# A graph network on one core: 36 edge steps gathered from x itself, edge features loaded later, last chunks stored in pieces

**Profiler page.** The page is one execution under the profiler, slowest core; times in us unless marked ns, Lnnn a source line. Parts: engine busy times, 40 slices in busy tenths (PEclk is TensorE's granted clock), DMA queues, the critical chain, the costliest instruction groups (busy, mean ns, idle before and its releaser), DMA issues.

```text
span 3285.1 us, 23912 instructions
## 1 busy us (share of the span) xinstructions
PE 2501.2 (76%) x6216; PEld 1181.5 (36%) x6216; DVE 1456.1 (44%) x3424; ACT 185.8 (6%) x422; POOL 2390.9 (73%) x2530
## 2 busy tenths in 40 slices
PE   7666666666664878788887888688888888888877
PEld 5322222222221633333333333264334443434435
DVE  2655555555555633343333333323333343333337
ACT  1000000000000600000000000010000000000005
POOL 4777777777776677777777777667777777777765
PEclk8888887888887999999999999899999999999989
DMA  7666666666665767677777777677777777777764
GB/s 246 212 223 225 231 228 227 234 232 216 214 217 186 233 239 240 240 251 240 244 240 250 245 240 240 215 254 245 246 251 245 251 252 250 251 252 249 245 206 152
DMA packets 266245, 768.45 MB, mean 234 GB/s; under 512 B 55443, under 2 KB 114942, under 8 KB 228862
## 3 DMA queue, kind: packets, MB, share of 16 engines
q0 software_dynamic: 121920, 334.13, 33.0%
q1 hardware_dynamic: 85342, 353.85, 28.0%
q10 hardware_dynamic: 58848, 78.93, 8.1%
HBM read 420.30 MB, written 346.40 MB: 233 GB/s over the span
## 4 chain that ended last, share of the span: by engine, by line
POOL 43%; PE 19%; DMA 18%; issue 16%; ACT 2%; DVE 2%; DVEq 0%; ACTq 0%; POOLq 0%
POOL gath L539 42%; DMA gath<-table,src_sb 17%; PE edge_ps L779 7%; PE edge_ps L777 3%; PE side_ps L699 3%; PE edge_ps L755 3%; PE edge_ps L699 2%; POOL gath L566 1%; ACT x_sb L650 1%; DMA gath<-runs,end_row 0%; DVE hist L406 0%; ACT gath L650 0%; DVE hist L371 0%; ACT hist L590 0%; PE edge_ps L790 0%
## 5 line engine op out<-in xcount | busy, mean ns | idle before, releaser
L539 POOL DMA_INDIRECT gath<-table,src_sb x2346 | 2219.8, 946 | 766.6 <-issue 687.2
L371 DVE SCALAR_TENSOR_TENSOR hist<-hist,lift,edge_ps 128x256 f32<-128x256 f32 x2346 | 1126.7, 480 | 1644.0 <-PE edge_ps L779 1168.1
L779 PE MATMUL edge_ps<-gath,ident 128*128 128x512 f32 x1564 | 857.3, 631 | 343.7 <-DMA gath<-table,src_sb 343.1
L777 PE MATMUL edge_ps<-w_e,he_sb 128*128 128x512 f32 x1564 | 814.0, 603 | 1.0 <-DVE hist L429 0.5
L755 PE MATMUL edge_ps<-gath,ident 128*128 128x512 f32 x782 | 509.9, 774 | 337.6 <-DMA gath<-table,src_sb 320.2
L779 PEld LDWEIGHTS edge_ps<-gath,ident 128*128 128x128 f32 x1564 | 287.2, 195 | 800.8 <-DMA gath<-table,src_sb 541.9
L777 PEld LDWEIGHTS edge_ps<-w_e,he_sb 128*128 128x128 f32 x1564 | 297.3, 196 | 347.8 <-issue 332.1
L755 PEld LDWEIGHTS edge_ps<-gath,ident 128*128 128x128 f32 x782 | 162.7, 239 | 626.9 <-issue 349.0
L609 ACT COPY hv_sb<-side_ps 128x256 f32<-128x256 f32 x147 | 54.7, 372 | 2877.4 <-PE edge_ps L779 1867.6
L566 POOL DMA_INDIRECT gath<-runs,end_row x147 | 151.1, 1028 | 49.0 <-issue 43.6
L707 PE MATMUL edge_ps<-dst_f,onehot 128*128 128x512 f32 x200 | 79.8, 524 | 12.8 <-DVE onehot L297 12.8
(11 more groups left out here) (126 smaller groups left out, 951.4 us busy)
## 6 DMA issues: line engine op xcount, KB each, us to landing
runs<-hist SPq DMA_DIRECT2D x291, 1024.0 KB, 5.2
he_sb<-in_he ACTq DMA_DIRECT2D x194, 256.0 KB, 2.9
gath<-table,src_sb POOLq DMA_INDIRECT x2346, 3.3
table<-hist SPq DMA_DIRECT2D x72, 256.0 KB, 3.4
back_T<-x1T ACTq DMA_DIRECT2D x98, 128.0 KB, 3.2
back_T<-in_xT ACTq DMA_DIRECT2D x49, 128.0 KB, 2.3
x_sb<-in_x SPq DMA_DIRECT2D x49, 128.0 KB, 4.7
back_T<-msgT ACTq DMA_DIRECT2D x49, 128.0 KB, 5.7
```

What stands on the lines that cost most here:

```text
L371: state = V.scalar_tensor_tensor(hist[:, s % H, :], hist[:, (s - 1) % H, :], lift[:, t:t + 1], edges, ALU.add, ALU.max)
L539: pool.indirect_dma_start(gath[:, s % G, :], None, tables[r], bass.IndirectOffsetOnAxis(src_sb[:, t:t + 1], 0)).then_inc(gathered[s % G // ...
L777: T.matmul(bank, he_sb[:, c % NHE, at:at + P], w_e[r - 1][:, :], start=True, stop=False)
L779: last = T.matmul(bank, ident[:, :], flat(gath[:, s % G:s % G + 2, :]), start=False, stop=True)
```

**Starting point.**

| what | value |
|---|---|
| median of 3 runs | 3288.48 us (3286.64 to 3290.74) |
| profiled execution, its own time | 3286.94 us |
| its span | 3285.1 us |
| POOL busy | 2390.9 us (73%) |
| PE busy | 2501.2 us (76%) |
| DVE busy | 1456.1 us (44%) |
| L539 edge gathers, x2346 | mean 946 ns, idle before them 766.6 us, of it issue 687.2 us |
| L707 matmuls of the picks, x200 | mean 524 ns |
| chain that ended last | POOL 43%, PE 19%, DMA 18%, issue 16% |
| DMA | 768.45 MB, mean 234 GB/s |

**Reference program.**

```python
# L0
theta_x = (x[dst] - x[src]) @ theta_w.T + theta_b
phi_x = x[src] @ phi_w.T + phi_b
out = segment_max(relu(theta_x + phi_x), dst)
x = layernorm(x + where(isfinite(out), out, 0))
# L1
hv = x @ W_in + b_in
for W, b in ((W_u0, b_u0), (W_u1, b_u1)):
    m = relu(concatenate([hv[src], edge_attr_64]) @ W + b)
    hv = where(has_in, segment_max(m, dst) + hv, hv)
x = layernorm(x + relu(hv @ W_ro + b_ro))
```

**Patch.** Three things are done.

1. The first 36 steps of round 0 (`RAW`) gather rows of x, not of the table, and start when the first 36 columns of `src` have landed. PE transposes each pair of gathered tiles, ACT copies them to `back_T`, and PE multiplies them by `w_diff` into the PSUM bank (`turn_raw`, `multiply_raw`). For that the transposed x is no longer kept in the gather ring: ACT's queue loads all of it into `hv_sb`, in 11 pieces, and `back` of round 0 reads it there and is not loaded again. The weight and bias stage moves from step 32 to step 64 (`LATE_TURN` 1 to 3), and the weight loads are issued after the raw steps.
2. `first_he`, the loads of a round's first four chunks of edge features (1 MB), is issued later: for round 1 after the table has been written, not before; for round 2 in the middle of the unit loop.
3. The last 3 chunks of a round are stored in pieces of two steps (before: the last chunk alone).

```diff
 SC = 8
+SMALL_CHUNKS = 3
 CHUNKS = -(-STEPS // SC)
...
 NONE, SPARE = SLOTS, SLOTS + 1
-XT_BUFS, ROW_BUFS, UNIT_BUFS = 12, 8, 4
+ROW_BUFS, UNIT_BUFS = 8, 4
+XT_FIRST, XT_UNITS = 4, 3
+RAW = G
 CONV, NEXT0, NEXT1, OUT = range(4)
-LATE_TURN = 1
+LATE_TURN = 3
 WEIGHTS_AT = (LATE_TURN + 1) * BODY
...
-        xT_ring = lambda u: slots(gath, 0, XT_BUFS, u)
+        xT_tiles = lambda u: hv_sb[:, unit(u)[0]:unit(u)[1], :]
+        xT_parts = [(u, u + 1) for u in range(XT_FIRST)]
+        xT_parts += [(u, min(u + XT_UNITS, NU)) for u in range(XT_FIRST, NU, XT_UNITS)]
+        raw_T = lambda n: back_T[:, n % 2 * 2:n % 2 * 2 + 2, :]
         rows = lambda u: slots(gath, 0, ROW_BUFS, u)
...
         staged = lambda u: slots(hist, 2 * UNIT_BUFS, UNIT_BUFS, u)
-        assert 2 * XT_BUFS <= G and 2 * (ROW_BUFS + UNIT_BUFS) <= G and 4 * UNIT_BUFS <= H
+        assert 2 * (ROW_BUFS + UNIT_BUFS) <= G and 4 * UNIT_BUFS <= H
...
         back_ps = side_ps[:, 0, 0:D]
+        raw_ps = lambda n: side_ps[:, n % 2, :]
         weights_ps = [edge_ps[:, BANKS, :], edge_ps[:, BANKS + 1, :], side_ps[:, 0, :]]
...
         weights_mult = sem("weights_mult")
-        xT_landed = [sem(f"xT_landed{b}") for b in range(XT_BUFS)]
+        xT_landed = [sem(f"xT_landed{b}") for b in range(len(xT_parts))]
+        first_src = sem("first_src")
+        raw_turned = sem("raw_turned")
+        raw_out = sem("raw_out")
         staged_written = [sem(f"staged_written{b}") for b in range(UNIT_BUFS)]
...
-        last_pieces = (STEPS - (CHUNKS - 1) * SC) // GS
+        def pieces(c):
+            lo, hi = c * SC, min((c + 1) * SC, STEPS)
+            step = GS if c >= CHUNKS - SMALL_CHUNKS else SC
+            return [(t, min(t + step, hi)) for t in range(lo, hi, step)]
         def stores(n):
-            return sum(last_pieces if m % CHUNKS == CHUNKS - 1 else 1 for m in range(n % NS, n + 1, NS))
+            return sum(len(pieces(m % CHUNKS)) for m in range(n % NS, n + 1, NS))
...
         edge_loads = [
-            (src_sb[:, :], a["src"]), (dst_i, a["dst"]),
+            (src_sb[:, RAW:], a["src"][:, RAW:]), (dst_i, a["dst"]),
             (next_i[0:P - 1, 0:1], a["dst"][1:P, 0:1]), (next_i[0:P - 1, 1:2], a["dst"][1:P, STEPS - 1:STEPS]),
...
         def first_feed(n):
-            return n if n <= 2 * TILES else 2 * n - 2 * TILES
+            return max(0, n - TILES) if n <= 2 * TILES else 2 * n - 3 * TILES
...
         def fed_tile(f):
-            return f if f < 2 * TILES else TILES + f // 2
+            return TILES + f if f < TILES else (3 * TILES + f) // 2
...
                     s = r * STRIDE + t
+                    if s == 0:
+                        for written, n in all_written(staged_written, 1):
+                            dve.wait_ge(written, n)
                     if r == 0 and t == WEIGHTS_AT:
...
         def _(sp):
+            sp.dma_start(src_sb[:, 0:RAW], a["src"][:, 0:RAW]).then_inc(first_src, 16)
             for to, of in conv_loads:
...
                     n = r * CHUNKS + c
-                    piece = GS if c == CHUNKS - 1 else SC
-                    for t in range(c * SC, min((c + 1) * SC, STEPS), piece):
+                    for t, end in pieces(c):
                         s = r * STRIDE + t
-                        sp.wait_ge(state_done, groups_to(s + piece - 1))
-                        sp.dma_start(runs_by_part[:, t:t + piece, :], hist[:, s % H:s % H + piece, :]
+                        sp.wait_ge(state_done, groups_to(r * STRIDE + end - 1))
+                        sp.dma_start(runs_by_part[:, t:end, :], hist[:, s % H:s % H + end - t, :]
                                      ).then_inc(stored[n % NS], 16)
...
                            allow_small_or_imprecise_dtypes=True).then_inc(consts_made, 1)
-            for u in range(NU):
-                lo, hi = unit(u)
-                if u >= XT_BUFS:
-                    pool.wait_ge(product, u - XT_BUFS + 1)
-                pool.dma_start(flat(xT_ring(u)), a["xT"][:, lo * D:hi * D]).then_inc(xT_landed[u % XT_BUFS], 16)
-
             def gather_edges(r):
...
                         pool.wait_ge(group_summed, groups_to(s - G))
-                    pool.indirect_dma_start(gath[:, s % G, :], None, tables[r],
+                    if s == RAW:
+                        pool.wait_ge(edges_loaded, 16 * len(edge_loads))
+                        for written, n in all_written(staged_written, 1):
+                            pool.wait_ge(written, n)
+                    pool.indirect_dma_start(gath[:, s % G, :], None, a["x"] if s < RAW else tables[r],
                                             bass.IndirectOffsetOnAxis(src_sb[:, t:t + 1], 0)
...
             for r in range(ROUNDS):
-                for written, n in all_written(staged_written, r + 1):
-                    pool.wait_ge(written, n)
                 if r == 0:
-                    pool.wait_ge(edges_loaded, 16 * len(edge_loads))
-                if r > 0:
+                    pool.wait_ge(first_src, 16)
+                else:
+                    for written, n in all_written(staged_written, r + 1):
+                        pool.wait_ge(written, n)
                     for written, n in all_written(turned_written, r):
...
                         act.wait_ge(back_product, fed_tile(f - 4) + 1)
-                    of = a["xT"] if r == 0 else (x1T, msgT)[s]
+                    of = (x1T, msgT)[s]
                     act.dma_start(back_T[:, f % 4, :], of[:, i * D:(i + 1) * D]).then_inc(back_loaded[f % 4], 16)
...
             def feed_edges(r):
-                load_back(r * TILES)
-                load_back(r * TILES + 1)
+                if r > 0:
+                    load_back(r * TILES)
+                    load_back(r * TILES + 1)
                 for i in range(TURNS):
...
                         keep_back(r * TILES + t)
-                        if t + 2 < TILES:
+                        if r > 0 and t + 2 < TILES:
                             load_back(r * TILES + t + 2)
...
+            for n, (first, end) in enumerate(xT_parts):
+                lo, hi = unit(first)[0], unit(end - 1)[1]
+                act.dma_start(flat(hv_sb[:, lo:hi, :]), a["xT"][:, lo * D:hi * D]).then_inc(xT_landed[n], 16)
             for u in range(NU):
                 stage(0, u)
+            for n in range(RAW // 2):
+                act.wait_ge(raw_turned, n + 1)
+                if n >= 2:
+                    act.wait_ge(group_summed, n - 1)
+                A.copy(flat(raw_T(n)), raw_ps(n)).then_inc(raw_out, 1)
             act.wait_ge(cleared, CLEARS)
...
             feed_edges(0)
-            first_he(1)
             for u in range(NU + 3):
...
                     stage(1, u - 3)
+            for written, n in all_written(staged_written, 2):
+                act.wait_ge(written, n)
+            first_he(1)
             for written, n in all_written(turned_written, 1):
...
             feed_edges(1)
-            first_he(2)
             for u in range(NU):
                 turn_out(1, u)
+                if u == NU // 2:
+                    first_he(2)
             for written, n in all_written(turned_written, 2):
...
                     pe.wait_ge(back_kept, n)
-                lefts = [back_T[:, f % 4, :] for f in feeds(n)]
+                lefts = [back_T[:, f % 4, :] for f in feeds(n)] if r > 0 else [hv_sb[:, n, :]]
                 linear(back_ps, lefts, ((w_theta,), (w_in_n1,), (w_in_ro, w_ro))[r],
...
+            def turn_raw(n):
+                pe.wait_ge(gathered[n], 2 * 16)
+                if n >= 2:
+                    pe.wait_ge(raw_out, n - 1)
+                for k in range(2):
+                    for h in range(KH):
+                        last = T.transpose(raw_ps(n)[:, k * D + h * P:k * D + (h + 1) * P],
+                                           gath[:, 2 * n + k, h * P:(h + 1) * P], ident[:, :])
+                last.then_inc(raw_turned, 1)
+
+            def multiply_raw(n):
+                if n + 1 < RAW // 2:
+                    turn_raw(n + 1)
+                pe.wait_ge(raw_out, n + 1)
+                for k in range(2):
+                    last = linear(edge_bank(0, 2 * n)[:, k * D:(k + 1) * D], [raw_T(n)[:, k, :]], [w_diff])
+                return last
+
             def first_rows():
+                turn_raw(0)
                 for g in range(GROUPS):
...
                     for t in range(g * GS, (g + 1) * GS, 2):
-                        pe.wait_ge(gathered[t % G // 2], 2 * 16 * pairs_in_slot(t))
-                        last = T.matmul(edge_bank(0, t), ident[:, :], flat(gath[:, t % G:t % G + 2, :]),
-                                        start=True, stop=True)
+                        if t < RAW:
+                            last = multiply_raw(t // 2)
+                        else:
+                            pe.wait_ge(gathered[t % G // 2], 2 * 16 * pairs_in_slot(t))
+                            last = T.matmul(edge_bank(0, t), ident[:, :], flat(gath[:, t % G:t % G + 2, :]),
```

(7 more changed lines are left out.)

**Effect.** Run time went down by 1.1%.

| kernel | time, median | ratio to before, 95% interval |
|---|---|---|
| before | 3288.16 us (4 runs, 3286.64 to 3290.74) | |
| after | 3251.16 us (4 runs, 3248.66 to 3252.20) | 0.9886 [0.9874, 0.9899] |

The account below looks back on a forecast made before the run. The node table, then POOL, were taken to bound the start of round 0. Of 45 us off POOL's queue 34 stay, and round ends give 4: 3288.5 - 34 - 4 = 3250.5 us, likely between 3240 and 3267.

Parts of the forecast that it names:

- 34 us at the start of round 0: Start of round 0: of 45 us taken from POOL's queue, 34 us stay after table delay, raw pairs and weight stage.
- 4 us at the round ends: Ends of rounds: loading features later and storing in pieces gives back about 1 to 2 us per round, 4 in all.
- 36 x 1.25 = 45 us leave POOL's queue: Start of round 0: 36 gathers of 1.25 us each go out while the table is made, removing 45 us.
- The table gets 5 us later by the added traffic: Table of round 0: 4.7 MB more must move before it is complete, charged as 5 us of delay.
- The raw pairs on PE: Round 0: 18 pairs of 2.5 us finish near 108; step 72 is gathered at about 110, not 146, leaving 36 us.
- The weight stage costs 2 us with a full ring: Round 0: the late weight and bias stage now meets a full ring, which takes back 2 us.
- The half clock on PE as the way to a slower kernel: Raw phase: pairs take twice 2.5 us, table 12 us late, step 72 about 165 us, time about 3305; slower: 0.02.

**Why the prediction was right, and where its terms were off.**

The forecast was 3250.5 us and the measured time 3251.2 us. The main cause is the one forecast. POOL issues the gathers of round 0 without a pause, 1.25 us each, and 36 of them, gathers of x, now go out while the table is being made. The proof is the kernel in which only those 36 gathers were held back until the table's products were ready: it took 3280.3 us, 6.8 us less than the kernel before beside it, so 30 of the 37 us were lost again. With the gathers of x alone, and the two smaller parts of the change undone, the kernel took 3260.6 us against 3288.7.

But the sum is closer than its terms. It was 34 us at the start of round 0 and 4 us at the round ends; the traces show 28.5 and 9.7 us. That the two errors cancel is luck.

- **36 x 1.25 = 45 us leave POOL's queue.** Right. The gathers kept their length (946 ns), and with 24 raw steps and not 36 the time rose by 9.2 us. (The last gather of round 0 before is at 1034.05 us; 1032.80, which the forecast took for it, is the one ahead. 978.0 us over 781 intervals give the same 1.25.)
- **The table gets 5 us later by the added traffic.** It got 11.3 us later, and the added gathers are the small part: with the same 36 gathers, but the transposed x issued piece by piece, the products of the table ended at 54.2 us, 2.1 us later than before. What the forecast did not see is that the transposed x, loaded by ACT in a burst of 6.4 MB, holds SyncE in the issue of three small loads that stand ahead of the first table store, 25.2 us where it had been 14.4. PE found no free bank for 8.3 us, its granted clock stood at 0.50 when it went on, and the products ended at 63.3 us. Moving the small loads gave 7.7 us back, and pacing the burst 8.1 us.
- **The raw pairs on PE (two gathered tiles of x each, transposed and multiplied) set when step 72 is gathered, at 110 us.** Wrong in which engine is last. PE finished its raw pairs at 106.8 us, forecast 108, but from its first gather from the table at 68.0 until the weight stage POOL never waited for a pair by more than 0.9 us; it was POOL's own 36 gathers from that late start that ended at 113.7. So 32.3 us were left at step 72 and not 36: the 45 less 12.0 us of late start and 0.6 of waiting. A pair took 2.17 us and not 2.5, since its transposes took 0.44 us and not the 0.67 of those behind round 0. The product is hidden by a hair: with it doubled, 3.9 us a pair, the kernel took 3282.2 us.
- **The weight stage costs 2 us with a full ring.** It was 3.75 us of waiting, 3.45 over an ordinary gap; with the stage at step 96 and not 64 the time fell by 3.4 us.
- **4 us at the round ends.** Too small by more than half. POOL's idle time between its last gather and the join fell from 11.8, 10.5 and 9.9 us to 7.1, 7.8 and 7.9. The kernel before with those two parts alone was 7 to 9 us faster (ratio 0.9974 [0.9965, 0.9983]), with the later loads of edge features alone 4.5 us, with the stores in pieces alone 2.7 us, the last within its noise. The last gather of round 0 had taken 6.58 us to land with 1 MB of features and a 1 MB store on the way, and takes 2.83 now (7.51 with the raw gathers alone, 2.93 with the other two parts alone); the forecast charged 1 to 2 us a round for a row that had 3.7 us to give.
- **The half clock on PE as the way to a slower kernel.** It did not come in the raw phase: PE's raw pairs ran at 1.73 us for eight matmuls, 0.216 us each, in one unbroken row of work at a granted clock of 1.00 from 68 to 108 us. It came earlier, behind PE's stall in the table's products, and cost about 1.8 us there. The price given for a half clock in the raw phase, 5.0 us a pair, was not tested; the doubled product, at 3.9 us a pair, took 31 of the 37 us back.

Two steps fell short by 5.5 us together and one was too small by 5.7. The right time says less for the forecast than its mechanism does.

**What to carry to other kernels.**

When one engine issues gathers back to back, look for those that can be issued before the thing that all of them wait for, by doing part of the work another way for them; that pays as long as the other way is shorter per gather than the issue (2.17 against 2.50 us a pair here). When loads are moved to another queue and issued in a burst, look at what every other queue has to issue in that time: a small load at the head of a queue of stores can hold them all, and pacing the burst gave 8.1 us here. At the end of a stage, the data that can wait and the size of the last store are worth a look in the row of the last transfer's landing.

**What the runs showed of the hardware.**

- The issue of a small load on SyncE's queue is not of a fixed length. The two loads of 127 x 4 bytes took 10.1 us in the kernel before, 21.6 with a burst of 6.4 MB and the gathers beside them, 16.0 with the burst alone, 7.9 with the burst paced, and 2.8 at 45 us, when the transposed x had landed. Put two places ahead, they took 6.2 us and a load of 64 KB behind them took 18.3.
- How long a transfer takes to land depended as much on what else was on the way: the last gather of round 0, 128 rows of 1 KB, landed in 6.58 us before and in 2.83 us after, and in 7.51 us with the raw gathers but features loaded early and chunks stored whole. One table store of 256 KB took 13.71 us to land beside the burst and the raw gathers.
- PE stood from 24.5 to 32.8 us in the changed kernel. Its granted clock was 0.50 from 30 us to about 36 us, and the 132 matmuls that followed took 30.54 us, against 28.77 where PE had stood 1.4 us and the clock stayed at 1.00.
